# First attention of a fused two-layer block: outputs made transposed, in four column groups, for two tiles at a time

**Profiler page.** One profiled execution on the slowest core, in us unless ns is written; L12 is line 12 of the kernel. 1 busy time (PEld: TensorE's weight loads), 2 busy tenths in 40 slices (PEclk: granted clock), 3 DMA queues, 4 the chain that ended last, 5 costly groups with the idle time before them and its releaser, 6 DMA issues.

```text
span 192.6 us, 3992 instructions
## 1 busy us (share of the span) xinstructions
PE 170.6 (89%) x1327; PEld 150.7 (78%) x1327; DVE 128.0 (66%) x458; ACT 80.6 (42%) x223; POOL 91.7 (48%) x114
## 2 busy tenths in 40 slices
PE   7799999999987999559998789899999799999950
PEld 7333958998887998547887677789999799999950
DVE  2797889889863554634878976989764252548525
ACT  2215537533332433241634045855456363837200
POOL 4620020078547726600027287770387787878700
PEclk9999999999999999988999999999999999999997
DMA  6999000411424474686122102314142552111142
GB/s 201 286 395 399 27 0 0 167 27 27 103 36 97 81 176 172 76 353 214 41 63 75 31 27 51 51 36 127 35 97 52 105 63 43 54 38 38 37 119 101
DMA packets 13317, 19.85 MB, mean 103 GB/s; under 512 B 2121, under 2 KB 8590, under 8 KB 13298
## 3 DMA queue, kind: packets, MB, share of 16 engines
q1 hardware_dynamic: 10640, 14.59, 22.0%
q0 software_dynamic: 2368, 4.61, 14.0%
q10 hardware_dynamic: 290, 0.41, 0.6%
HBM read 14.68 MB, written 5.18 MB: 103 GB/s over the span
## 4 chain that ended last, share of the span: by engine, by line
PE 33%; POOL 18%; DMA 18%; issue 13%; DVE 12%; ACT 1%; POOLq 1%; ACTq 0%; DVEq 0%; SPq 0%
DMA xg<-z_rows,idx 8%; POOL xg L449 8%; POOL yg L463 5%; PE bank L1490 4%; POOL y_tokens L472 4%; PE bank L1506 3%; DMA y_rows<-keys_home 3%; PE bank L1713 3%; PE bank L1595 2%; DMA pb<-in_pack_b 2%; PE bank L1741 2%; PE bank L1697 2%; POOL rstd L433 2%; PE bank L1496 2%; PE bank L1605 2%
## 5 line engine op out<-in xcount | busy, mean ns | idle before, releaser
L449 POOL DMA_INDIRECT xg<-z_rows,idx x48 | 48.8, 1017 | 39.1 <-issue 23.7
L433 POOL TENSOR_TENSOR rstd<-ve,neg_half 128x2 f32<-128x2 f32 (+1 forms) x15 | 10.8, 727 | 33.8 <-DVE ve L861 33.7
L671 ACT ACTIVATE hT<-bank,w1s 128x128 f32<-128x128 f32 x64 | 18.2, 371 | 15.9 <-PE bank L1730 15.7
L463 POOL DMA_INDIRECT yg<-y_rows,pos x16 | 16.2, 1011 | 10.7 <-DMA y_rows<-keys_home 4.4
L671 ACT ACTIVATE hT<-bank,wmore 128x128 f32<-128x128 f32 x56 | 15.9, 373 | 10.8 <-PE bank L1730 9.6
L1730 PE MATMUL bank<-xT,w1s 128*128 128x128 f32 x128 | 17.3, 278 | 1.2 <-DVE xT L1157 0.7
L1730 PEld LDWEIGHTS bank<-xT,w1s 128*128 128x128 f32 x128 | 15.6, 192 | 1.7 <-DVE xT L1157 0.8
L1741 PE MATMUL bank<-w1s,hT 128*128 128x128 f32 x128 | 16.2, 276 | 0.0
L1628 PE MATMUL bank<-pa,xg 128*128 128x128 f32 x48 | 10.3, 280 | 6.2 <-DMA xg<-z_rows,idx 6.2
L1741 PEld LDWEIGHTS bank<-w1s,hT 128*128 128x128 f32 x128 | 15.2, 192 | 0.0
L1730 PE MATMUL bank<-xT,wmore 128*128 128x128 f32 x112 | 14.6, 275 | 0.0
(11 more groups left out here) (215 smaller groups left out, 364.4 us busy)
## 6 DMA issues: line engine op xcount, KB each, us to landing
w1s<-in_w SPq DMA_DIRECT2D x8, 512.0 KB, 7.2
w0s<-in_w SPq DMA_DIRECT2D x9, 384.0 KB, 6.2
y_rows<-keys_home SPq DMA_DIRECT2D x12, 128.0 KB
xg<-z_rows,idx POOLq DMA_INDIRECT x48, 3.5
y_rows<-PT SPq DMA_DIRECT2D x5, 128.0 KB, 1.9
X<-in_x SPq DMA_DIRECT2D x2, 256.0 KB, 3.7
rope<-in_rope_q SPq DMA_DIRECT2D x1, 512.0 KB, 9.1
y_tokens<-sel SPq DMA_DIRECT2D x1, 512.0 KB, 10.2
```

The costliest lines, as they stand in the source:

```text
L433: nc.gpsimd.tensor_tensor(rstd[:, g, n, first:end], ve[:, g, n, first:end], neg_half[:, first:end], ALU.pow).then_inc(s["ln_rstd", g], len ...
L449: nc.gpsimd.indirect_dma_start(xg[g][:, j, 0:z_rows[layer][g].shape[1]], None, z_rows[layer][g], bass.IndirectOffsetOnAxis(ap=idx[:, g, j: ...
L463: nc.gpsimd.indirect_dma_start(yg[:, k], None, y_rows[layer][g], bass.IndirectOffsetOnAxis(ap=pos[:, g, k:k + 1], axis=0)).then_inc(yg_in[ ...
L671: nc.scalar.activation(hT[:, i % 3, c * P:(c + 1) * P], up_bank(g, j, half)[:, o:o + P], ACT.Gelu, bias=bias).then_inc(s["h1_set"], 1)
```

**Timings so far.**

| what | us |
|---|---|
| median of three runs | 189.9 |
| the three runs | 189.58, 189.90, 192.93 |
| span of the profiled execution | 192.6 |
| TensorE matmuls busy | 170.6 (89%) |
| VectorE busy | 128.0 (66%) |
| ScalarE busy | 80.6 (42%) |
| GpSimd busy | 91.7 (48%) |

**Computes.**

```python
q = (tgt @ Wq.T).reshape(b, t, H, HD).transpose(0, 2, 1, 3)
k = (src @ Wk.T).reshape(b, s, H, HD).transpose(0, 2, 1, 3)
v = (src @ Wv.T).reshape(b, s, H, HD).transpose(0, 2, 1, 3)
scores = jnp.einsum('bhtd,bhsd->bhts', q, k) / np.sqrt(D // H)
scores = jnp.where(mask, scores, -jnp.inf)
attn = jax.nn.softmax(scores, axis=-1)
out = jnp.einsum('bhts,bhsd->bhtd', attn, v)
return out.transpose(0, 2, 1, 3).reshape(b, t, d) @ Wo.T
...
x = x + _L0_xattn_ref(ctx_1024, _layernorm(x), mask_BxS2_bk1, Wq, Wk, Wv, Wo)
x = x + _L0_ffn_ref(_layernorm(x), ...)   # one shared expert, one routed of eight
x = x + _L1_xattn_ref(_layernorm(x), ctx_1024, ...)
x = x + _L1_ffn_ref(_layernorm(x), ...)   # two routed of eight
```

**Change tried.** The operands of the output matmuls change places. The values (32 columns of one group of four heads) are the weights, and the blocks of PT of two tiles, 256 columns, move; the result is written to 32 of the 128 partitions of the bank, one group of partitions for each block of heads. Four such matmuls give the outputs of two tiles already transposed, and four more, with a table of ones by head as the weights, give the sums of the exponents, repeated for each of the 128 rows of the transposed result. VectorE takes the reciprocal of these 128x256 sums and multiplies, straight into the operand of the multiplication by Wo. The transposes of the outputs and ScalarE's copies of them are gone, the rows are added for two tiles at a time, and the orders of VectorE and TensorE are changed around this.

```diff
--- before.py
+++ after.py
@@ -55,7 +55,7 @@
 TURNS = {(0, 0): 0, (0, 1): 6, (1, 0): 12, (1, 1): 20}
 N0 = 16
 
-VC = HD1 + H0 // T
+VC = HD1
 PA_ = dict(ctxT=0, wkT=64, wvT=192, bm0s=320, bm0=336, wq=352, ident=480, woT=608, _end=736)
 PA_KEYS = PA_["wq"]
 PB_ = dict(qw=0, kw=128, vw=160, ow=192, rms=320, gate0=321, gate1=329, b1=337, bm1=369, bm1s=373,
...
@@ -414,8 +414,8 @@
 
             def ones_of_values():
                 pool.wait_ge(s["pb_in"], 16)
-                nc.gpsimd.tensor_copy(V0[:].rearrange("p b c v -> p (b c) v")[:, :, HD1:],
-                                      over_rows(b_("bm1", H1), B * T)).then_inc(s["table_set"], 1)
+                nc.gpsimd.tensor_copy(ones_hd[:].rearrange("p (h d) -> p h d", h=H1),
+                                      over_cols(b_("bm1", H1), HD0)).then_inc(s["table_set"], 1)
 
             def more_tables():
                 nc.gpsimd.tensor_copy(w1s[:, :, WB1:WB2], b_("b1", E * C1).rearrange("p (e c) -> p e c", e=E))
...
@@ -596,14 +596,8 @@
             def turned_probs0(g, t):
                 act.wait_ge(s["pT_psum", g], t + 1)
                 if g:
-                    act.wait_ge(s["e_psum", 0], t + 1)
+                    act.wait_ge(s["e_psum", 0], t // 2 + 1)
                 copy(PT[:, t].rearrange("p c q -> p (c q)"), tile_bank(g, t)[:]).then_inc(s["pT_set", g], 1)
-
-            def turned_outputs0(g, t):
-                act.wait_ge(s["eT_psum", g], t + 1)
-                if g:
-                    act.wait_ge(s["o0_psum", 0], t + 1)
-                copy(eT[:, t], tile_bank(g, t)[:, 2 * P:3 * P]).then_inc(s["eT_set", g], 1)
 
             def turned_rows(layer, g, h):
                 act.wait_ge(s["zT_psum", g], 2 * layer + h + 1)
...
@@ -697,10 +691,6 @@
             turned_probs0(0, 1)
             turned_probs0(0, 2)
             turned_probs0(0, 3)
-            turned_outputs0(0, 0)
-            turned_outputs0(0, 1)
-            turned_outputs0(0, 2)
-            turned_outputs0(0, 3)
             turned_rows0(1, 1)
             exponent0(1, 0)
             exponent0(1, 1)
...
@@ -910,23 +896,24 @@
                     dve.wait_ge(s["pT_psum", 0], t + 1)
                 v.tensor_tensor(Sc[:, t], scores, over_cols(mx0[:, t], SC), ALU.subtract).then_inc(s["s_sub", g], 1)
 
-            def normalise0(g, t):
-                dve.wait_ge(s["e_psum", g], t + 1)
+            def normalise0(g, h):
+                dve.wait_ge(s["e_psum", g], h + 1)
                 if g:
-                    dve.wait_ge(s["en_set", 0], t + 1)
-                    dve.wait_ge(s["eT_psum", 0], t + 1)
-                outs = tile_bank(g, t)[:, 0:T * VC].rearrange("p (c v) -> p c v", c=T)
-                v.reciprocal(rs0[:, t].rearrange("p (c h) -> p c h", c=T), outs[:, :, HD1:]).then_inc(s["rs0_set"], 1)
-                dve.wait_ge(s["rs0_set"], g * T + t + 1)
-                over_heads = rs0[:, t].rearrange("p (c h) -> p c h", c=T).unsqueeze(3).to_broadcast([P, T, H1, HD0])
-                v.tensor_tensor(en[:, t].rearrange("p (c h d) -> p c h d", c=T, h=H1),
-                                outs[:, :, 0:HD1].rearrange("p c (h d) -> p c h d", h=H1), over_heads,
-                                ALU.mult).then_inc(s["en_set", g], 1)
-
-            def attended0(g, t):
-                dve.wait_ge(s["o0_psum", g], t + 1)
-                v.tensor_tensor(X[:, g, t], X[:, g, t], tile_bank(g, t)[:, 3 * P:4 * P],
-                                ALU.add).then_inc(s["x0_set", g], 1)
+                    dve.wait_ge(s["en_set", 0], h + 1)
+                    dve.wait_ge(s["o0_psum", 0], 2 * h + 2)
+                both = tile_bank(g, 2 * h)
+                halves = slice(2 * h, 2 * h + 2)
+                v.reciprocal(rsT[:, halves].rearrange("p t q -> p (t q)"), both[:, 2 * P:4 * P]
+                             ).then_inc(s["rs0_set"], 1)
+                dve.wait_ge(s["rs0_set"], 2 * g + h + 1)
+                v.tensor_tensor(eT[:, halves].rearrange("p t q -> p (t q)"), both[:, 0:2 * P],
+                                rsT[:, halves].rearrange("p t q -> p (t q)"), ALU.mult).then_inc(s["en_set", g], 1)
+
+            def attended0(g, h):
+                dve.wait_ge(s["o0_psum", g], 2 * h + 2)
+                rows = X[:, g, 2 * h:2 * h + 2].rearrange("p t d -> p (t d)")
+                v.tensor_tensor(rows, rows, tile_bank(g, 2 * h + 1)[:, 2 * P:4 * P],
+                                ALU.add).then_inc(s["x0_set", g], 2)
 
             def context_norm():
                 dve.wait_ge(s["ctx_in"], 16)
...
@@ -1261,13 +1248,9 @@
             normalise_a(1, 1)
             normalise0(0, 0)
             normalise0(0, 1)
-            normalise0(0, 2)
-            normalise0(0, 3)
             attended0(0, 0)
+            statistics_A(0, 0)
             attended0(0, 1)
-            attended0(0, 2)
-            statistics_A(0, 0)
-            attended0(0, 3)
             statistics_A(0, 1)
             less_maximum0(1, 2)
             normalise_A(0, 0)
...
@@ -1279,20 +1262,16 @@
             scaled_rows(0)
             route_place(0, 0)
             normalise0(1, 0)
+            route_rows(0, 0)
             normalise0(1, 1)
-            normalise0(1, 2)
-            route_rows(0, 0)
             select_first(0)
             hidden("s0", 0)
-            normalise0(1, 3)
             context_norm()
             attended0(1, 0)
+            statistics_A(1, 0)
             attended0(1, 1)
-            attended0(1, 2)
-            statistics_A(1, 0)
-            attended0(1, 3)
+            statistics_A(1, 1)
             hidden("s0", 1)
-            statistics_A(1, 1)
             shared_done(0, 0)
             normalise_A(1, 0)
             normalise_A(1, 1)
...
@@ -1497,22 +1476,22 @@
                               ident)
                 last.then_inc(s["pT_psum", g], 1)
 
-            def outputs0(g, t):
-                if t == 0:
+            def outputs0(g, h):
+                if h == 0:
                     pe.wait_ge(s["v0_set"], g + 1)
                     pe.wait_ge(s["table_set"], 3)
-                pe.wait_ge(s["pT_set", g], t + 1)
-                for c in range(4):
-                    last = mm(tile_bank(g, t)[:, c * VC:(c + 1) * VC], PT[:, t, c], V0[:, g, c], start=True, stop=True)
+                pe.wait_ge(s["pT_set", g], 2 * h + 2)
+                both = tile_bank(g, 2 * h)
+                for k in range(2):
+                    for c in range(T):
+                        last = mm(both[c * VC:(c + 1) * VC, 2 * k * P:2 * (k + 1) * P],
+                                  ones_hd[:] if k else V0[:, g, c], PT[:, 2 * h:2 * h + 2, c], start=True, stop=True)
                 last.then_inc(s["e_psum", g], 1)
 
-            def turn_outputs0(g, t):
-                pe.wait_ge(s["en_set", g], t + 1)
-                tr(tile_bank(g, t)[:, 2 * P:3 * P], en[:, t], ident).then_inc(s["eT_psum", g], 1)
-
             def project0(g, t):
-                pe.wait_ge(s["eT_set", g], t + 1)
-                mm(tile_bank(g, t)[:, 3 * P:4 * P], eT[:, t], a_("woT", D), start=True, stop=True).then_inc(s["o0_psum", g], 1)
+                pe.wait_ge(s["en_set", g], t // 2 + 1)
+                mm(tile_bank(g, t // 2 * 2 + 1)[:, (2 + t % 2) * P:(3 + t % 2) * P], eT[:, t], a_("woT", D), start=True,
+                   stop=True).then_inc(s["o0_psum", g], 1)
 
             def turn_rows(layer, g, h):
                 if layer:
...
@@ -1761,19 +1740,13 @@
             probs0(0, 2)
             probs0(0, 3)
             outputs0(0, 0)
+            turn_rows0(1, 1)
             outputs0(0, 1)
-            outputs0(0, 2)
-            turn_outputs0(0, 0)
-            turn_outputs0(0, 1)
-            outputs0(0, 3)
-            turn_outputs0(0, 2)
             project0(0, 0)
             project0(0, 1)
+            scores0(1, 2)
             project0(0, 2)
-            turn_outputs0(0, 3)
-            turn_rows0(1, 1)
             project0(0, 3)
-            scores0(1, 2)
             scores0(1, 3)
             probs0(1, 0)
             probs0(1, 1)
...
@@ -1788,20 +1761,14 @@
             ups0("s0", 0)
             outputs0(1, 0)
             outputs0(1, 1)
-            outputs0(1, 2)
             inverse(0, 0)
-            outputs0(1, 3)
-            turn_outputs0(1, 0)
-            turn_outputs0(1, 1)
-            turn_outputs0(1, 2)
             gates0("s0", 1)
             project0(1, 0)
             project0(1, 1)
             project0(1, 2)
+            project0(1, 3)
             select_blocks(0)
-            turn_outputs0(1, 3)
             ups0("s0", 1)
-            project0(1, 3)
             downs0("s0", 0)
             turn_blocks(0, 0, 1)
             gates0((0, 0), 0)
```

More of the change, by code:

```diff
@@ L112, in two_moe_layers @@
         mx0 = sb("mx0", [P, T, H0])
-        rs0 = sb("rs0", [P, T, H0])
+        ones_hd = sb("ones_hd", [P, VC])
         yg = sb("yg", [P, 2 * T, D])
-        en, eT = yg[:, 0:T], yg[:, T:2 * T]
+        rsT, eT = yg[:, 0:T], yg[:, T:2 * T]
         csq = sb("csq", [B * SC, D])
```

(2 more changed lines are left out.)

**Predicted.** The prediction took a serial chain changing engines as the bound, with VectorE almost never idle from 20 to 48 us. Some 2 us late at each batch's routing gave 189.9 + 4 = 193.9 us, range 190 to 198.

**Effect.** Change in run time: +2.0%.

The changed kernel is slower: the ratio to the kernel before is 1.0201, 95% interval 1.0155 to 1.0248, so about 193.7 us beside 189.9 us; the interval lies on both sides of 2 per cent. Measured again beside other runs of the kernel before, the ratio was 1.0132 (1.0042 to 1.0222).

The account below looks back on a forecast made before the run.

Parts of the forecast that it names:

- the cost of the wide reciprocal: On VectorE: about 6.5 ns a column, so an estimated 1.8 us for one reciprocal of 256 columns.
- VectorE's extra work: Four pairs of tiles cost VectorE about 4.5 us more; fewer, wider additions give 0.5 us back.
- the middle, no gain: TensorE's output matmuls: about 2 us per pair if only neighbouring column groups overlap, against about 2.2 us before.
- 197 us for groups one after another: TensorE's column groups in series: sixteen instructions of a pair take 3.8 us, and the kernel 197 us.
- strongest way to a kernel that is not slower: Reciprocal at about one column per ns, four column groups together: each pair shorter on both engines, 188 us.
- 2 us of delay for each batch's routing: VectorE's longer work makes the first batch's routing some 2 us late and the second's 2 more.
- a chance of 0.54: Whole kernel slower by over 2%: 0.54; within 2%: 0.38; faster by over 2%: 0.08.

**Why the forecast of a slower kernel held, and what it left out.**

The main cause of the loss that the runs show is VectorE's reciprocal of 256 columns. It took 1.75 us four times in the changed kernel, 7.0 us, where eight of 16 columns took 2.0 us. With only 16 columns divided, and TensorE's clock kept at 1.00 up to 55 us in both by matmuls of no use, whose results nothing reads, the first gather that waits for the second batch's indices came 1.9 us earlier (54.56 against 56.50 us; the kernel before had it at 55.21 us). The ratio to the kernel before went from 1.0126 (1.0062 to 1.0190) to 0.9969 (0.9927 to 1.0010), 1.6 per cent or 3 us, with intervals that don't meet. But the kernel with 16 columns had matmuls of no use at 56 and 81 us as well, so how much of these 3 us beyond the 1.9 us is the reciprocal's is not shown; without any such matmuls the two ratios, 1.0132 (1.0042 to 1.0222) and 1.0071 (1.0026 to 1.0117), are not clear of each other. Added to the kernel before, with nothing else changed, four unused reciprocals of 148 columns, 4.3 us, made it about 2.4 us slower (190.78 and 192.2 us beside 188.02 to 189.94 us), though the first of these two executions had a fall of clock as well.

- The forecast took the cost of the wide reciprocal from two narrow ones, 203 ns for 8 columns and 255 ns for 16, as 6.5 ns a column and 1.8 us. That held: 1749 ns, (1749 - 255) / 240 = 6.2 ns a column, and one of 148 columns lies on the same line with 1080 ns. A multiply goes from 291 ns for 128 columns to 424 ns for 256, 1.04 ns a column, so a reciprocal's column costs six times as much. The Trainium skill's page "VectorE: DVE Perf Modes", in its section "Walkthrough: the 8-slice pipeline in each mode", says that reciprocal is an iterated hardware division with a repeat count of 8. The trace's six times fits an operation that is repeated; it does not show the count.
- The forecast put VectorE's extra work at 4.5 us less 0.5; busy time rose by 4.2 us, from 128.0 to 132.2.
- On TensorE the forecast took the middle, no gain, from column groups of which only neighbours overlap. That term was mis-sized: sixteen instructions of a pair took 1.07 us, not 2. Eight start in 0.43 us, 0.054 us each, where a 256-column instruction on the whole array took 0.24 us, so all four groups run together although each fp32 matmul is two instructions in a row on the same group. The Trainium skill's page "TensorE: Matmul & The Clock Gate", section "Part 3: Packing small matmuls — row/col tiling", says that matmuls in different column tiles run concurrently; the trace agrees, with a factor of 0.24 / 0.054 = 4.4 between these two rows. That is more than four groups can give, so the whole-array row must hold some other time as well. The forecast's 197 us for groups one after another doesn't come out of its own terms: four pairs at 1.6 us more each on top of 193.9 us are 200 us.
- That gain on TensorE, about 1.1 us a pair, was worth little. With 16 columns divided and the clock kept up, the first gather of the first batch came 1.3 us before that of the kernel before (37.71 against 39.00 us), and the first gather behind the second batch's indices 0.65 us (54.56 against 55.21 us); from 26 to 31 us the chain of waits ran on VectorE even there. The forecast's strongest way to a kernel that is not slower, a cheap reciprocal and four groups together for 188 us, had the groups right and the reciprocal wrong; with 16 columns divided the kernel took 189.59 to 191.44 us, and 187.94 to 190.02 us with the clock kept up.
- The sum had 2 us of delay for each batch's routing from VectorE, 4 us in all, because VectorE was read as having almost no idle time from 20 to 48 us. It was busy 24.7 of these 28 us in the kernel before, so 3.3 us were idle, and the chain of waits ran on TensorE (busy 27.4 of the 28 us). With the clock kept up, the delay against the kernel before was 0.7 us at the first batch's gathers and 1.3 us at the gathers behind the second batch's indices. Against the same kernel with 16 columns it was 2.0 and 1.9 us: the 2 us came once, and did not add up to 4.
- What the sum left out is the clock. TensorE, with less to do and VectorE's division to wait for, was busy 1.25 and 1.31 us of 2 us from 28 to 32 us and 0.71 of 2 us from 42 to 44 us; the granted clock then stood at 0.50, 1.2 GHz, from 34 to 36 us and from 44 to 50 us, and a selection of rows took 3.75 us instead of 1.89. In the profiled run this cost 4.7 us by the gathers behind the second batch's indices, as matmuls of no use in the waits showed (61.22 to 56.50 us). By the ratios it is less: matmuls of no use at four places took the kernel with 16 columns from 1.0071 (1.0026 to 1.0117) to 0.9969 (0.9927 to 1.0010), 1.0 per cent, and others at four places the changed kernel from 1.0201 (1.0155 to 1.0248) or, as measured again, 1.0132 (1.0042 to 1.0222) to 1.0126 (1.0062 to 1.0190), which is not clear of no change.

So the total, 193.7 us by the ratio against a forecast of 193.9 us, was right in part by luck. VectorE delayed the routings less than forecast, TensorE gained where none was forecast, and the clock, which wasn't in the sum, worked the other way; that it made up just the difference is not shown by the times, and measured again the loss was 1.3 per cent, 2.5 us, where 4 us were forecast. The 2 per cent that the forecast gave a chance of 0.54 to be passed lie inside the interval of the ratio.

That the new orders and TensorE's waits, with the falls of clock, are the only cause does not hold: with the clock at 1.00 up to 55 us the changed kernel was still 1.3 us late at the gather behind the second batch's indices, and 1.3 per cent slower. That the wide reciprocal is the only cause does not hold either: with 16 columns divided and the clock free to fall the kernel was 1.0071 (1.0026 to 1.0117) of the kernel before. A first ratio of that kernel, 1.0275, came from executions at a mean clock of 0.964 to 0.972, where the second had 0.978 to 0.994. The division of 16 columns leaves out part of the scaling, so its routing is of other rows; the number of blocks is fixed, but an influence of the rows on gathers was not tried. An exact division that is as cheap was not tried either, nor the changed kernel with its clock held after 55 us.

**What to carry to other kernels.**

Before sums are repeated so that a division needs no transpose, count the columns that the reciprocal then gets: here 256 columns at 6.2 ns outweighed eight transposes and eight copies. Four 32-column groups in one array shorten TensorE's work, but the work of the engine that reads the results stays on the chain: here, even with a short division, 0.65 us was left of the gain at the second batch's indices. When a change takes work from TensorE and leaves it waiting, look at the granted clock in small windows behind each wait, and compare kernels at a mark inside the program where later transfers haven't yet spread the times.

**What the runs showed of the hardware.**

- Four column groups of 128x32 fp32 weights ran together: eight 256-column instructions started in 0.43 us, 0.054 us each, against 0.24 us for one on the whole array.
- VectorE's reciprocal of fp32 rose by one line with its columns: 255 ns for 16, 1080 ns for 148, 1749 ns for 256, about 6.2 ns a column.
- The fall of clock is not the same in each execution. The kernel with 16 columns divided had 1.00 from 28 to 39 us in one trace and 0.69 in the other, and the first gathers behind the second batch's indices were 3.0 us apart between the two. The changed kernel had 0.50 from 34 to 36 us and from 44 to 50 us in both of its traces.
- In the kernel before, TensorE was idle for 1.8 us at 57 us and the clock stayed at 1.00 from 60 to 70 us; in the first trace of the kernel with 16 columns divided it was idle for 1.6 us at 56 us and had 0.84 from 60 to 70 us. In the kernel before with the added division the clock fell to 0.50 at 40 us, after TensorE had been busy 9.89 of the 10 us from 28 to 38 us. The idle time alone did not tell whether the clock fell.
